# A fused attention and routed-FFN block on one NeuronCore: rotary angles made once, variance offsets folded in, and a tile's sixteen score products on four row groups into four banks

## The chip, the cores and the metric

One core of a Trainium2 chip runs the whole block. TensorE (PE) multiplies; VectorE (DVE), ScalarE (ACT) and GpSimd (POOL) do the rest; SyncE's queue (SP) issues most DMAs, GpSimd's the gathers. Each engine runs its own instructions in the order written, and waits for the others on semaphores. The metric is the device time of one execution in microseconds, as the median of a few runs; smaller is better. TensorE's clock has two levels, 2.4 and 1.2 GHz; the profile shows the granted one as 1.00 and 0.50.

## The reference

```python
x = x + ga * attn(layernorm(x) * (1 + ca) + sa)      # x: (8, 1024, 256); 16 heads of 32
x = x + gb * ffn (layernorm(x) * (1 + cb) + sb)

# attn: q, k softmaxed over the 32 columns of a head, k smeared with its predecessor
attn = tril(einsum('bhid,bhjd->bhij', q, k) * mask)  # mask decays in heads 0..7, is one in 8..15
o    = einsum('bhij,bhjd->bhid', attn / (attn.sum(-1) + eps), v)
out  = layernorm(silu(p) * o @ W_out)

# ffn: the 127 rows of each batch with the largest router weight
sel  = sort(top_k(x @ router_w, 128)[:127])
q, k = rope(heads(rmsnorm(x_sel) @ wq), pos), rope(heads(rmsnorm(x_sel) @ wk), pos)
a    = softmax(q @ k.T / sqrt(hd) + m_sel)           # 16 heads of 16, 127 x 127
x2   = (x_sel + a @ v @ wo) + gelu(rmsnorm(.) @ w1) @ w2
out  = x * (1 - sel_mask), with x2 * w_sel set at sel
```

The rotation of a row depends on its position alone: cos and sin of position times eight fixed frequencies.

## The kernel before, in words

The eight batches of 1024 rows are cut into eight tiles of 128 rows each, 64 tiles t. Causal attention without a softmax over scores is done tile by tile with a carried state. One pass of `slot_work` on every engine is one slot; i is the tile's number in its batch. A slot's TensorE order (lines 816 to 887) is: k of tile t+1 (`project_k`), transposes of q (L828), smeared and transposed keys of t (L804, L811), v and p of t (`project_vp`), the first eight score products (`scores(0)`, L791), transposes of the keys back to rows (L840, into bank 1), q of t+1 (`project_q`, bank 0), transposes of z for t+2 (L719, bank 4), denominators (L777), the other eight scores, the output product of t−1 (L783), the state update U (L867, bank 0), the product with the carried state (L874), the transposed gate (L769) and the sums over values (L884). Scores go to banks 2 and 3 only, r % 2, so the second half waits until VectorE has masked the first half out of them (`probs_a`).

VectorE (lines 1506 to 1580) does both softmaxes' maxima, shifts and sums, the running key sums (L1429, a scan), the gate (L1453), the masks on the scores (L1534, L1550), the reciprocal of the denominators (L1439), the product ogT (L1446) and four layer norms' statistics, each by bn_stats, bn_aggr and an addition of epsilon (`aggregate`, L1364). ScalarE (lines 1142 to 1181) copies accumulators out (qT L1150, ksT L1154, v L1129, k_nat L1164, zT L1108, U L1174, gateT L1178) and does exponents (L1124) and the tanh (L1132). GpSimd does the powers to −1/2 (L531), products and the state (L559 to L611).

The FFN of batch b−1 is cut into parts that run inside the slots of batch b, at places that the table `PART_AT` numbers; `hook(4 * i + n)` runs those of place 4i+n:

```python
PART_AT = {3: ["wf"], 4: ["wbc"], 5: ["rank0"], 6: ["rank1"], 7: ["least"], 8: ["thr"], 9: ["place"], 10: ["index"],
           12: ["index2"], 13: ["gathered"], 14: ["norm"], 15: ["hn"], 16: ["hnT"], 17: ["qkv"], 18: ["rope"], 19: ["mask"],
           20: ["mask_sel", "scores0"], 21: ["scores1"], 22: ["probs0"], 23: ["probs1"], 24: ["values"],
           25: ["foT", "plain", "wo", "hn2"], 26: ["hn2T"], 27: ["w1"], 28: ["with_y1", "gT"], 29: ["w2"]}
```

Each engine has its own hooks in its own order, so a part at place 4i+1 of ScalarE stands between two of ScalarE's steps of tile i, and everything behind it on ScalarE waits until its inputs have come. The last batch's FFN runs after the last slot. In the part `hnT` VectorE turns the 127 selected positions into reduced angles (L1671 to L1684), ScalarE takes their sines (L1213), and in `qkv` VectorE doubles the cosines and negates the sines (L1689, L1690). Places 4i−1 stand at the head of VectorE's slot, places 4i ahead of its gate.

## Time and profile before

| | us |
|---|---|
| runs, median of 3 | 1731.41 (1728.47 to 1738.88) |
| the profiled execution | 1738.86 |
| its span, first to last instruction | 1737.1 |
| PE busy | 1495.8 (86%), 17176 matmuls |
| DVE busy | 1295.6 (75%) |
| POOL busy | 768.0 (44%) |
| ACT busy | 684.9 (39%) |
| mean granted clock of TensorE | 0.875 |

The span has a setup of about 95 us, 64 slots up to 1609 us, and the last FFN behind them. A float32 product shows as two matmul passes, so sixteen score products are 32 rows of the profile. Neighbouring instructions of one kind are merged by the timeline, with their number behind an x; the square brackets give the engine's idle time before and what ended it. A busy share says nothing yet of a bound: an engine can be idle a tenth of the time and still be waited for.

### The profile page before, as it was taken

The page shows a single profiled execution, that of the slowest core. Times are in us where ns is not written, and L with a number is a line of the kernel's source. Part 1 is how long each engine was busy: PE and PEld are TensorE (multiplying, and loading weights), DVE is VectorE, ACT ScalarE, POOL GpSimd, SP SyncE. Part 2 cuts the span into 40 slices and gives each one's busy share as a digit, 9 for nine tenths or more (in the row PEclk, how much of TensorE's full clock was granted, in tenths as well). Part 3 has the DMA queues.
Part 4 walks back from the last instruction along what each step waited for, and adds up shares of the span by engine and source line. Part 5 has one row for each costly group of instructions (what it writes and reads, how often), then busy time and mean ns, then how long its engine had stood idle before and what let it go on. Part 6 is the DMA issues. An engine that isn't in the chain of part 4 may idle for free.

```text
span 1737.1 us, 43357 instructions
## 1 busy us (share of the span) xinstructions
PE 1495.8 (86%) x17176; PEld 1014.0 (58%) x17176; DVE 1295.6 (75%) x3389; ACT 684.9 (39%) x1311; POOL 768.0 (44%) x1125
## 2 busy tenths in 40 slices
PE   3399998999889999899889999899998998899245
PEld 1166666676557665566657665566566666577133
DVE  6589898777987688867987589866887679865431
ACT  2443453434534343434534444343524345342121
POOL 3545655435463355534463354533553344633300
PEclk8699998899988898999898898889989899898556
DMA  6000110100110010100110010100111001100100
GB/s 197 29 8 26 33 45 17 44 14 23 38 38 23 14 48 17 38 17 23 41 35 24 17 47 9 40 23 16 46 18 40 14 23 38 35 14 8 27 13 4
DMA packets 66441, 53.03 MB, mean 31 GB/s; under 512 B 32816, under 2 KB 60096, under 8 KB 66240
## 3 DMA queue, kind: packets, MB, share of 16 engines
q1 hardware_dynamic: 40992, 43.76, 8.0%
q0 software_dynamic: 25248, 6.49, 2.3%
q8 instruction: 137, 2.24, 0.5%
q14 instruction: 64, 0.52, 0.1%
HBM read 32.12 MB, written 17.87 MB: 29 GB/s over the span
## 4 chain that ended last, share of the span: by engine, by line
PE 45%; DVE 23%; POOL 12%; issue 11%; ACT 6%; DMA 1%; SPq 1%; POOLq 0%; DVEq 0%; ACTq 0%
PE ps L783 5%; PE ps L791 5%; PE ps L726 3%; PE ps L728 3%; PE ps L729 3%; PE ps L777 2%; PE ps L804 2%; DVE big L1594 2%; POOL rs L531 2%; DVE qkt L1429 2%; PE ps L1011 2%; PE ps L1023 2%; PE ps L736 2%; PE ps L988 1%; PE ps L874 1%
## 5 line engine op out<-in xcount | busy, mean ns | idle before, releaser
L531 POOL TENSOR_TENSOR rs<-ve,nhalf 128x1 f32<-128x1 f32 x192 | 122.2, 637 | 331.4 <-DVE ve L1364 331.2
L726 PE MATMUL ps<-Whl,zT 128*128 128x512 f16 x512 | 203.0, 396 | 36.0 <-DVE t L1467 19.3
L574 POOL TENSOR_TENSOR gate<-gate,rec 128x512 f32<-128x512 f32 x64 | 67.3, 1052 | 306.9 <-DVE rec L1439 306.7
L728 PE MATMUL ps<-Whl,zT 128*128 128x512 f16 x512 | 202.3, 395 | 0.0
L729 PE MATMUL ps<-Whl,zT 128*128 128x512 f16 x512 | 202.3, 395 | 0.0
L791 PE MATMUL ps<-qkt 32*128 32x128 f32 x2048 | 169.1, 306 | 0.2
L783 PE MATMUL ps<-Wo_s,ogT 128*128 128x256 f32 x512 | 165.1, 479 | 3.8 <-DVE ogT L1446 3.8
L791 PEld LDWEIGHTS ps<-qkt 32*128 32x128 f32 x2048 | 142.4, 207 | 17.1 <-issue 12.0
L1124 ACT ACTIVATE qk_e<-qk_e,w_max 128x512 f32<-128x512 f32 x128 | 91.6, 715 | 116.0 <-DVE qk_e L1408 78.1
L783 PEld LDWEIGHTS ps<-Wo_s,ogT 128*128 128x128 f32 x512 | 119.8, 242 | 30.0 <-DVE ogT L1446 4.1
L1396 DVE TENSOR_REDUCE qk_max<-ps 128x16 f32<-128x512 f32 x128 | 87.5, 684 | 49.5 <-PE ps L736 49.3
L777 PE MATMUL ps<-blocks,qkt 128*128 128x4 f32 x512 | 73.7, 267 | 56.5 <-DVE gate L1453 36.5
L1114 ACT ACTIVATE z<-hbuf,z_shift,rs 128x256 f32<-128x256 f32 x64 | 38.4, 600 | 211.3 <-POOL z_shift L539 211.3
L726 PEld LDWEIGHTS ps<-Whl,zT 128*128 128x128 f16 x512 | 51.2, 100 | 103.2 <-issue 67.6
L777 PEld LDWEIGHTS ps<-blocks,qkt 128*128 128x128 f32 x512 | 70.1, 212 | 62.5 <-POOL qkt L568 34.1
L729 PEld LDWEIGHTS ps<-Whl,zT 128*128 128x128 f16 x512 | 51.8, 101 | 65.6 <-issue 8.9
L568 POOL TENSOR_TENSOR qkt<-qkt 128x512 f32<-128x512 f32 x64 | 82.2, 1285 | 0.0
L1550 DVE TENSOR_TENSOR stage<-ps,mask 128x1024 f32<-128x1024 f32 x64 | 74.8, 1169 | 9.8 <-PE ps L791 9.8
L1429 DVE TENSOR_TENSOR_SCAN qkt<-decay,qkt,ksd 128x128 f32<-128x128 f32 x112 | 65.5, 626 | 22.0 <-ACT ksd L1139 22.0
L1174 ACT ACTIVATE Uc<-ps 128x128 f32<-128x128 f32 x64 | 17.3, 271 | 162.2 <-PE ps L867 162.2
L1534 DVE TENSOR_TENSOR stage<-ps,mask 128x1024 f32<-128x1024 f32 x64 | 77.8, 1216 | 3.1 <-PE ps L791 3.0
L736 PE MATMUL ps<-bias,ones_bf 32*128 32x512 bf16 x256 | 76.4, 394 | 2.8 <-DVE ogT L1446 2.8
(325 smaller groups left out, 3579.7 us busy)
## 6 DMA issues: line engine op xcount, KB each, us to landing
xt<-in_L_attn_x_dram SPq DMA_DIRECT2D x64, 128.0 KB, 3.4
out_dram<-ob SPq DMA_DIRECT2D x64, 128.0 KB, 1.7
x_rows<-x SPq DMA_DIRECT2D x64, 128.0 KB, 2.4
mod_b<-mod_rows SPq DMA_DIRECT2D x8, 640.0 KB, 4.1
mod_f<-mod_rows SPq DMA_DIRECT2D x8, 384.0 KB, 4.8
Wf<-in_L_ffn_w_dram SPq DMA_DIRECT2D x2, 1024.0 KB, 9.4
mod_a<-mod_rows SPq DMA_DIRECT2D x8, 256.0 KB, 3.6
big<-in_L_wmod_dram SPq DMA_DIRECT2D x1, 1536.0 KB
```

What stands on the lines that cost most here:

```text
L531: pool.tensor_tensor(dst, src, nhalf[0:dst.shape[0], :], ALU.pow).then_inc(done, 1)
L568: pool.tensor_tensor(qz, zcum, qT, ALU.mult).then_inc(qz_ready, 1)
L726: pe.matmul(ps[:, bank, :], zT[:, i % 2, 0, c, :], Whl[:, 0, c, nn], start=(first and c == 0), stop=False)
L728: pe.matmul(ps[:, bank, :], zT[:, i % 2, 0, c, :], Whl[:, 1, c, nn], start=False, stop=False)
L729: mm = pe.matmul(ps[:, bank, :], zT[:, i % 2, 1, c, :], Whl[:, 0, c, nn], start=False, stop=(not first and c == DC - 1))
L736: return pe.matmul(ps[:, bank, :], ones_bf[rows, :], bias3[rows, E * n:E * (n + 1)], start=first, stop=not first)
L777: mm = pe.matmul(ps[:, 5, 4 * g:4 * (g + 1)], qz[:, g, :], blocks[:], start=True, stop=True)
L783: mm = pe.matmul(ps[:, 1, 0:D], ogT[:, c, :], Wo_s[:, c, :], start=(c == 0), stop=(c == EC - 1))
L791: mm = pe.matmul(ps[:, 2 + r % 2, g * P:(g + 1) * P], ksT[q, g, :], qT[q, g, :], start=True, stop=True)
L1124: act.activation(rows, rows, ACT.Exp, scale=w_max[:, n:n + 1]).then_inc((q_exp, k_exp)[n], 1)
L1396: step(dve.tensor_reduce(qk_max[:, n, :], ps[:, n, :].rearrange("p (h d) -> p h d", d=HD), AX, ALU.max))
L1429: ins = dve.tensor_tensor_scan(zcum[:, g, :], (decay_1[:, g:g + 1] if g < 2 else ones_f[:, 0:1]).to_broadcast([P, P]), ksd[:, g, :] if g < ...
```

## The change

Three things are changed.

1. **Scores.** All sixteen score products of a tile run together, for each g on four row groups r into banks 2, 3, 1 and 4. Since banks 1 and 4 are needed, the transposes of the keys back to rows go ahead of them into bank 0, the projection of q into bank 0 waits for their copy (`k_nat_ready`), the transposes of z wait for the masks (`probs_b`), and ScalarE's copy of zT stands behind the exponent of q. VectorE does both mask products in a row. Its hooks 4i−1 move behind the shift of k, its hooks 4i behind the masks; TensorE's hooks 4i+1 stand behind the denominators.
2. **Rotations.** The angles of all 4 x 1024 positions are reduced by VectorE in slots 1 to 3 of the first batch (`angles`), ScalarE takes four sines of them in slot 4 (`rotations`), SyncE's queue stores the table to DRAM in slot 7, and each FFN gathers its 127 rows of 32 values from there in place of the positions. The part `hnT` has nothing to do on VectorE, and the part `qkv` begins with the rotation itself.
3. **Statistics.** Each bn_aggr reads a third triple (0, 0, 256 eps) beside the two of bn_stats, so that its variance contains epsilon; the addition behind it goes, and the power reads `mv`. Waits for `var3` and `var4` stand before the steps that read the mean.

```diff
-            def scores(r0):
+            score_bank = (2, 3, 1, 4)
+
+            def scores():
 
                 for g in range(G):
-                    for r in (r0, r0 + 1):
+                    for r in range(4):
                         q = slice(QUAD * r, QUAD * (r + 1))
-                        mm = pe.matmul(ps[:, 2 + r % 2, g * P:(g + 1) * P], ksT[q, g, :], qT[q, g, :],
+                        mm = pe.matmul(ps[:, score_bank[r], g * P:(g + 1) * P], ksT[q, g, :], qT[q, g, :],
                                        start=True, stop=True)
                 return mm
...
                 project_vp(t, i)
                 hook(4 * i)
                 pe.wait_ge(ks_ready, t + 1)
+                after(pe, u_ready, t)
+                for g in range(G):
+                    mm = pe.transpose(ps[:, 0, g * P:(g + 1) * P], ksT[:, g, :], ident[:])
+                mm.then_inc(kb_psum, 1)
                 pe.wait_ge(qT_ready, t + 1)
-                scores(0).then_inc(scores_a, 1)
-
                 pe.wait_ge(k_shifted, t + 2 if more else t + 1)
-                for g in range(G):
-                    mm = pe.transpose(ps[:, 1, g * P:(g + 1) * P], ksT[:, g, :], ident[:])
-                mm.then_inc(kb_psum, 1)
+                pe.wait_ge(v_ready, t + 1)
+                scores().then_inc(scores_done, 1)
                 if more:
+                    pe.wait_ge(k_nat_ready, t + 1)
                     project_q(t + 1, i + 1)
+                denominators(t)
+                hook(4 * i + 1)
+                pe.wait_ge(probs_b, t + 1)
                 if not (last and i >= NT - 2):
-                    pe.wait_ge(v_ready, t + 1)
                     z_transpose(t + 2)
-                denominators(t)
-                pe.wait_ge(probs_a, t + 1)
-                scores(2).then_inc(scores_b, 1)
-                pe.wait_ge(k_nat_ready, t + 1)
-                hook(4 * i + 1)
                 if tail:
                     output(t - 1)
 
+                pe.wait_ge(k_nat_ready, t + 1)
...
@@ ScalarE, slot_work
-                act.activation(k_nat[:], ps[:, 1, :].rearrange("p (g t) -> p g t", g=G), ACT.Copy
+                act.activation(k_nat[:], ps[:, 0, :].rearrange("p (g t) -> p g t", g=G), ACT.Copy
                                ).then_inc(k_nat_ready, 1)
-                if not (last and i >= NT - 2):
-                    z_copy(t + 2, i)
-
                 hook(4 * i + 1)
                 if more:
                     exps(t + 1, 0, 0)
+                if not (last and i >= NT - 2):
+                    z_copy(t + 2, i)
...
+                if first and i == 4:
+                    rotations()
...
+            def rotations():
+
+                act.wait_ge(s["ang_ready"], 1)
+                src = ang.rearrange("p n (j d) -> p n j d", d=8)
+                act.activation(table[:, :, 0, :], src[:, 1], ACT.Sin)
+                act.activation(table[:, :, 1, :], src[:, 1], ACT.Sin)
+                act.activation(table[:, :, 3, :], src[:, 0], ACT.Sin)
+                act.activation(table[:, :, 2, :], src[:, 0], ACT.Sin, scale=-1.0).then_inc(s["trig_ready"], 1)
...
@@ VectorE
                 dve.memset(pad[:], 0.0)
-                link(dve.bn_aggr(mv[:, k, :], bn1[:, n, :]))
-                dve.tensor_scalar(ve[:, k:k + 1], mv[:, k, 1:2], LN_EPS, None, ALU.add).then_inc(ready, 1)
+                dve.bn_aggr(mv[:, k, :], bn1[:, n, :]).then_inc(ready, 1)
...
-                if i > 0:
-                    hook(4 * i - 1)
                 if more:
                     softmax_a(t + 1, 1)
...
                     ln_1b()
+                if i > 0:
+                    hook(4 * i - 1)
                 key_sums(t, i)
-                if first and 3 <= i < 3 + DC:
-                    scale_rest(i - 3)
-                hook(4 * i)
+                if first and 1 <= i < 4:
+                    angles(i - 1)
+                if first and 4 <= i < 4 + DC:
+                    scale_rest(i - 4)
                 gating(t)
 
-                dve.wait_ge(scores_a, t + 1)
+                dve.wait_ge(scores_done, t + 1)
                 after(dve, sums_ready, t)
                 dve.tensor_tensor(probs[:, 0:2].rearrange("p r g i -> p r (g i)"), ps[:, 2:4, :],
                                   mask[:, 0:2].rearrange("p r g i -> p r (g i)"), ALU.mult).then_inc(probs_a, 1)
+                dve.tensor_tensor(probs[:, 2:4].rearrange("p r g i -> p r (g i)"), ps[:, 1:5:3, :],
+                                  mask[:, 2:4].rearrange("p r g i -> p r (g i)"), ALU.mult).then_inc(probs_b, 1)
+                hook(4 * i)
                 if more:
                     softmax_ka(t + 1, (i + 1) % 2)
                     softmax_a(t + 1, 0)
...
-                dve.wait_ge(scores_b, t + 1)
...
+            def angles(n):
+                fl = flink
+                if n == 0:
+                    dve.wait_ge(s["scattered"], 16)
+                    fl(dve.tensor_copy(pos_f[:], pos_i[:]))
+                    fl(dve.tensor_tensor(ang[:, 0, :].rearrange("p (j d) -> p j d", d=8),
...
```

What is moved shows best in slot five, where hooks 20 and 21 (`mask_sel`, `scores0`, `scores1`) stand. On ScalarE, from the copy of the selected mask on, with the semaphores that each waits for; big<-big,smx are the FFN's exponents, and `ss_ready` comes from VectorE. Before, and then changed:

```order
L1188 ACTIVATE msel<-ps 127x127 [waits msel_psum]
L1224 ACTIVATE big<-big,smx 127x127 [waits ss_ready]
L1224 ACTIVATE big<-big,smx 127x127 x7
L1164 ACTIVATE k_nat<-ps 128x512 [waits u_psum,kb_psum]
L1108 ACTIVATE zT<-ps 128x512 [waits vp_proj,zT_psum]
L1224 ACTIVATE big<-big,smx 127x127 [waits ss_ready]
L1224 ACTIVATE big<-big,smx 127x127 x7
L1124 ACTIVATE qk_e<-qk_e,w_max 128x512 [waits q_shifted]
L1174 ACTIVATE Uc<-ps 128x128 [waits state_ready,u_psum]
```
```order
L1209 ACTIVATE msel<-ps 127x127 [waits msel_psum]
L1243 ACTIVATE big<-big,smx 127x127 [waits ss_ready]
L1243 ACTIVATE big<-big,smx 127x127 x7
L1175 ACTIVATE k_nat<-ps 128x512 [waits u_psum,kb_psum]
L1243 ACTIVATE big<-big,smx 127x127 [waits ss_ready]
L1243 ACTIVATE big<-big,smx 127x127 x7
L1135 ACTIVATE qk_e<-qk_e,w_max 128x512 [waits q_shifted]
L1119 ACTIVATE zT<-ps 128x512 [waits vp_proj,zT_psum]
L1184 ACTIVATE Uc<-ps 128x128 [waits state_ready,u_psum]
```

k_nat waits for the same as before, and stands behind the same exponents; zT has moved from behind k_nat to behind q's exponent, past the second eight FFN exponents.

On VectorE, in the same slot, from the first step behind the key sums on; big<-ps,msel are the FFN's scores. Before, and then changed:

```order
L1711 SCALAR_TENSOR_TENSOR big<-ps,msel 127x8x127 [waits s_psum]
L1715 TENSOR_REDUCE smx<-big 127x8 [waits s_used]
L1716 TENSOR_SCALAR smx<-smx 127x8 [waits fdve_links]
L1453 SCALAR_TENSOR_TENSOR gate<-tanh_p,ps 128x512 [waits gateT_psum,tanh_ready]
L1534 TENSOR_TENSOR stage<-ps,mask 128x1024 [waits sums_ready,scores_a]
L1414 TENSOR_REDUCE k_sum<-qk_e 128x16 [waits k_exp]
L1396 TENSOR_REDUCE qk_max<-ps 128x16 [waits q_proj]
L1417 RECIPROCAL k_rec<-k_sum 128x16 [waits dve_links]
L1408 TENSOR_TENSOR qk_e<-ps,qk_max 128x512 [waits qT_psum]
L1420 TENSOR_TENSOR qk_e<-qk_e,k_rec 128x512 [waits dve_links]
L1379 SCALAR_TENSOR_TENSOR hbuf<-xt,mv,mod_a 128x256 [waits z_ready,rstd1,mod_a_loaded]
L1439 RECIPROCAL rec<-ps 128x16 [waits gd_ready,den_psum]
```
```order
L1471 SCALAR_TENSOR_TENSOR gate<-tanh_p,ps 128x512 [waits gateT_psum,tanh_ready]
L1555 TENSOR_TENSOR stage<-ps,mask 128x1024 [waits sums_ready,scores_done]
L1557 TENSOR_TENSOR stage<-ps,mask 128x1024
L1735 SCALAR_TENSOR_TENSOR big<-ps,msel 127x8x127 [waits s_psum]
L1739 TENSOR_REDUCE smx<-big 127x8 [waits s_used]
L1740 TENSOR_SCALAR smx<-smx 127x8 [waits dve_links]
L1432 TENSOR_REDUCE k_sum<-qk_e 128x16 [waits k_exp]
L1414 TENSOR_REDUCE qk_max<-ps 128x16 [waits q_proj]
L1435 RECIPROCAL k_rec<-k_sum 128x16 [waits dve_links]
L1426 TENSOR_TENSOR qk_e<-ps,qk_max 128x512 [waits qT_psum]
L1457 RECIPROCAL rec<-ps 128x16 [waits gd_ready,den_psum,dve_links]
```

The first FFN scores have moved from ahead of the gate to behind both mask products (stage<-ps,mask), and the second mask product from behind the reciprocal rec<-ps, where it was the next row, to behind the first.

On TensorE, in the same slot, from the transposes of the keys on (the projection of q is the six rows ps<-Whl,zT). Before, and then changed:

```order
L791 MATMUL ps<-qkt 128x128 [waits qT_ready,ks_ready]
L791 MATMUL ps<-qkt 128x128 x7
L840 MATMUL ps<-ident,qkt 128x128 [waits k_shifted]
L840 MATMUL ps<-ident,qkt 128x128 x3
L726 MATMUL ps<-Whl,zT 128x512 [waits u_ready,q_shifted,zT_ready]
L728 MATMUL ps<-Whl,zT 128x512
L729 MATMUL ps<-Whl,zT 128x512
L726 MATMUL ps<-Whl,zT 128x512
L728 MATMUL ps<-Whl,zT 128x512
L729 MATMUL ps<-Whl,zT 128x512
L736 MATMUL ps<-bias,ones_bf 128x512
L719 MATMUL ps<-ident,zhl 128x128 [waits zl_ready,zh_ready,v_ready]
```
```order
L848 MATMUL ps<-ident,qkt 128x128 [waits u_ready,ks_ready]
L848 MATMUL ps<-ident,qkt 128x128 x3
L802 MATMUL ps<-qkt 128x128 [waits v_ready,k_shifted,qT_ready]
L802 MATMUL ps<-qkt 128x128 x15
L735 MATMUL ps<-Whl,zT 128x512 [waits q_shifted,u_ready,zT_ready,k_nat_ready]
L737 MATMUL ps<-Whl,zT 128x512
L738 MATMUL ps<-Whl,zT 128x512
L735 MATMUL ps<-Whl,zT 128x512
L737 MATMUL ps<-Whl,zT 128x512
L738 MATMUL ps<-Whl,zT 128x512
L745 MATMUL ps<-bias,ones_bf 128x512
L786 MATMUL ps<-blocks,qkt 128x4 [waits gate_ready,qz_ready]
```

The projection of q, which waited for `u_ready`, `q_shifted` and `zT_ready`, waits for `k_nat_ready` as well.

## Rows read from the trace of the kernel before

**Rows 1.** The page: its head.
```profile
span 1737.1 us, 43357 instructions
```

**Rows 2.** Windows (from:to us, length, busy us and instructions, clock), first batch, fourth batch.
```profile
176.00:238.00 62.00, 61.73 (x861) 41.19 (x859) 56.39 (x145) 25.63 (x49) 35.44 (x54) 1.00 0.09 29
634.00:830.00 196.00, 178.03 (x2148) 121.86 (x2147) 156.45 (x418) 82.95 (x158) 92.48 (x134) 0.93 0.10 29
```

**Rows 3.** Timeline (start us, us, engine, line) of a plain slot: TensorE.
```profile
171.38 1.08 PE L804 MATMUL ps<-stage,qk_e 128*32 128x128 f32 x32
...
175.77 1.16 PE L791 MATMUL ps<-qkt 32*128 32x128 f32 x16
176.86 0.66 PE L840 MATMUL ps<-ident,qkt 128*128 128x128 f32 x4
...
179.06 0.40 PE L719 MATMUL ps<-ident,zhl 128*128 128x128 f16 x4
...
183.25 0.33 PE L867 MATMUL ps<-v_dec,k_nat 128*32 128x32 f32 x16
```

**Rows 4.** Timeline of the same slot: ScalarE.
```profile
176.37 0.68 ACT L1132 ACTIVATE tanh_p<-ps,p_half 128x512 f32<-128x512 f32 x1
177.55 0.60 ACT L1164 ACTIVATE k_nat<-ps 128x512 f32<-128x512 f32 x1 [0.50 <-PE ps L840]
179.49 0.60 ACT L1108 ACTIVATE zT<-ps 128x512 f16<-128x512 f16 x1 [1.34 <-PE ps L719]
180.96 0.72 ACT L1124 ACTIVATE qk_e<-qk_e,w_max 128x512 f32<-128x512 f32 x1 [0.87 <-DVE qk_e L1408]
```

**Rows 5.** Timeline of the same slot: VectorE.
```profile
170.06 0.69 DVE L1446 TENSOR_TENSOR ogT<-ps,gateT 128x512 f32<-128x512 f32 x1
...
177.08 0.69 DVE L1453 SCALAR_TENSOR_TENSOR gate<-tanh_p,ps 128x512 f32<-128x512 f32 x1 [0.23 <-ACT tanh_p L1132]
177.69 1.22 DVE L1534 TENSOR_TENSOR stage<-ps,mask 128x1024 f32<-128x1024 f32 x1
...
180.30 0.63 DVE L1408 TENSOR_TENSOR qk_e<-ps,qk_max 128x512 f32<-128x512 f32 x1
...
187.32 0.68 DVE L1446 TENSOR_TENSOR ogT<-ps,gateT 128x512 f32<-128x512 f32 x1
```

**Rows 6.** Timeline of slot five of the fourth batch: VectorE, ScalarE, TensorE.
```profile
740.90 1.22 DVE L1711 SCALAR_TENSOR_TENSOR big<-ps,msel 127x1016 f32<-127x1016 f32 x1 [2.80 <-PE ps L954]
...
743.60 2.44 ACT L1224 ACTIVATE big<-big,smx 127x127 f32<-127x127 f32 x8 [4.05 <-DVE smx L1716]
...
746.57 1.70 PE L954 MATMUL ps<-qkfT 32*127 32x127 f32 x16
...
750.12 0.33 PE L867 MATMUL ps<-v_dec,k_nat 128*32 128x32 f32 x16
...
756.90 0.98 PE L970 MATMUL ps<-ident,big 127*127 127x127 f32 x3 [2.84 <-ACT big L1230]
```

**Rows 7.** Timeline of slot four of the same batch.
```profile
711.96 0.12 DVE L1671 CAST pos_f<-pos_i 127x1 f32<-127x1 int32 x1
...
713.06 1.28 ACT L1213 ACT_TABLE_LOAD   x1
...
715.47 0.68 DVE L1453 SCALAR_TENSOR_TENSOR gate<-tanh_p,ps 128x512 f32<-128x512 f32 x1
...
716.30 1.84 PE L777 MATMUL ps<-blocks,qkt 128*128 128x4 f32 x8 [3.89 <-DVE gate L1453]
...
721.46 0.90 DVE L1689 COPY cos<-trig 127x8 f32<-127x8 f32 x2
```

**Rows 8.** Windows, behind the wait of slot four.
```profile
716.00:720.00 4.00, 3.70 (x24) 3.57 (x24) 3.97 (x8) 0.00 (x0) 0.00 (x0) 0.50 0.06 25
```

**Rows 9.** DMA issues: the FFN's gather of mask rows, us to landing.
```profile
mrow<-_ffn_attention_mask_dram,idx_m POOLq DMA_INDIRECT x8, 27.0
```

**Rows 10.** Groups by line (busy us, mean ns): the addition of epsilon.
```profile
L1364 DVE TENSOR_SCALAR ve<-mv 128x1 f32<-128x1 f32 x256 | 39.3, 154 | 8.8
```

More of the change, by code:

```diff
@@ L472, in _ @@
             clink(pool.memset(xbase[:], 0.0))
+            for n in range(4):
+                clink(pool.memset(bn1[:, n, 6:8], 0.0))
+                clink(pool.memset(bn1[:, n, 8:9], D * LN_EPS))
+            clink(pool.memset(fbn[:, 6:8], 0.0))
+            clink(pool.memset(fbn[:, 8:9], D * LN_EPS))
             clink(pool.memset(blocks[:], 0.0))
@@ L1542, in slot_work @@
                     sync()
+                invert(t)
+                if more:
                     softmax_kc((i + 1) % 2)
@@ L1796, in _ @@
             tail_f()
-            tail_g(NT - 1)
+            tail_g(B - 1, NT - 1)
             sync()
```

132 lines of the change are left out of this document (64 added, 68 removed).

## The prediction

> **What bounds the kernel now.** I read the span first [rows 1], then stretches of the windows view, then the timeline of one slot of each kind, engine by engine.
>
> A slot is the work of one 128-row tile; its length is the distance between two products ogT (L1446) on VectorE. In the first batch, which carries attention alone, it is 187.32 − 170.06 = 17.26 us [rows 5]. There TensorE is busy for 61.73 of 62 us at a granted clock of 1.00, VectorE for 56.39 [rows 2]. So TensorE bounds a plain slot, and VectorE is close behind. In the other seven batches the feed-forward part (FFN) of the batch before is woven in at places numbered 4i to 4i+3. There 196 us hold 178.03 of TensorE at a clock of 0.93 and 156.45 of VectorE [rows 2]: neither is full, and what decides is who waits for whom in slots two to seven. After the last tile the last FFN runs alone to the end of the span.
>
> **Scores.** Eight of the sixteen score products take from 175.77 to 176.86, 1.09 us; the other eight take as much, 2.18 us a tile. They alternate over two row groups. Sixteen products of the smeared keys, on four column groups, take 1.08 us [rows 3]. I take the sixteen scores on four row groups at 1.1 us, since that is the nearest row with four groups. The ends: 1.1 us if four overlap, 2.18 if no more than two do. TensorE's work per tile falls by 1.1 us, 64 times, 70 us. The Trainium skill (TensorEngine Tiling (Array Packing), section Theoretical Speedup) allows up to four times for a contraction of 32 or less; by that alone the sum would be those 70 us and the kernel would stand near 1661 us. The same page's section PSUM Bottleneck speaks against it: the copying out of the accumulators may become the bound instead. The rows decide between the two.
>
> **A plain slot after the change.** I keep the clock of the slot at 171.38 to 187.32. Projection of v and p ends as now; v is copied by 176.5, tanh ends at 177.05 [rows 4]. TensorE does the transposes of the keys first (0.6 us), waits for v some 0.2 us, and has its scores by 177.6. VectorE gates at 177.08 as now, then does both mask products back to back: one takes 1.22 us [rows 5], and the second one now stands ahead of the softmax of q. So the shift of q, which begins at 180.30 now, begins 1.15 us later and ends near 182.1. Behind it ScalarE does the exponent (0.72) and only then the copy of zT (0.60), which is at 179.49 now, ahead of the exponent [rows 4]. It ends near 183.4. TensorE waits for that copy before the state updates (L867), which start at 183.25 now [rows 3]; its own work up to there (scores 1.1 us shorter) would be over by 182.4. The 1.1 us are given back as a wait of 0.9 us. From L867 on nothing changes. **A plain slot costs +0.1 us**, 15 of them (8, and the slot zero of seven batches) +1.5 us. Bounds: −0.3 and +0.6 a slot, −5 to +9 in all.
>
> **Slot five, the dear one.** ScalarE does the FFN's exponents (L1224, 2.44 us for eight) and after them the copy k_nat. Now they wait for VectorE's FFN scores at 740.90, which stand ahead of the gate [rows 6]. After the change VectorE does those behind both mask products, the mask products wait for the attention's scores, and TensorE waits for k_nat before it projects q, because the keys are now transposed into the bank in which q is projected. Step by step: the FFN's scores on TensorE (L954, 1.7 us from 739.16) end at 740.9; key transposes (0.66) and scores (1.1) 742.6; two mask products 745.0; FFN scores on VectorE (1.22, again 1.22 for the maximum, 0.2) 747.6; exponents 2.44, 750.1; k_nat 0.6, 750.7. TensorE stands still from 742.6 to 750.7, 8 us, in which it now projects and computes denominators. Then: projection of q 1.7 (from 176.86 + 0.66 to 179.06 it is 1.6 [rows 3]), denominators 0.9, the second FFN scores 1.7 [rows 6], 755.0; VectorE's share of them 2.6, 757.6; ScalarE's exponents 2.44, 760.1, and behind these, in order, q's exponent 0.7 and zT 0.6: 761.4. Only now come the state updates, at 750.12 in the profile. The 3.9 us from there to the end of the sums are as now, so the last FFN transposition (L970) starts at 765.3 instead of 756.90 [rows 6], 8.4 us later; it runs slowly now, behind a wait of 2.84 us, and at full clock is 0.7 shorter: **+7.7 us at full clock**. The clock will not be full: after the wait of 3.89 us in slot four the granted clock is 0.50, the lower level of 1.2 GHz, for 716 to 720 [rows 7, 8]. Waits of 8 and of 4 us lie in the new slot; behind each I let 3 us of work take 6, which is +6; a part of it falls into waits. **+13 us**, between +7 and +16, seven times: +91 us.
>
> **Slot four, the gain.** The angles occupy VectorE from 711.96 to the gate at 715.47, 3.5 us, and TensorE waits 3.89 us for that gate. The doubling of the cosines and the negation of the sines cost 1.1 more from 721.46 [rows 7]. Both go. With the wait goes the slow stretch, 1.6 us of lost work in four [rows 8]. That makes 6.2. Against it: VectorE scales hn after the softmax of k rather than before, so TensorE waits for it 1 us longer, and the mask rows, whose gather takes 27.0 us to land [rows 9], are asked for at the end of slot four and can't come earlier. I take **−5.5 us**, between −3.5 and −7, seven times: −38 us. The table of rotations is gathered by the same queue with as many rows as the positions were: nothing.
>
> **The other slots of a batch**: slot one and two are full on VectorE, which loses four additions of 0.15 us a tile [rows 10], and gains waits for the scores: −0.5 together. Slot three hangs on GpSimd's two gathers: 0. Slot six: division and rescaling stand no longer ahead of the gate: −1.3. Slot seven: TensorE waits for k_nat behind ScalarE's copy: +0.9. Sum −0.9, seven times −6 us. In the last FFN, alone, the angles lie beside the projection on TensorE: 0.
>
> **The first batch** pays once: the angles of all 4096 positions, 12 passes of 256 or 512 columns. By 0.69 us for 512 [rows 5] and 0.3 to 0.4 for 256 that is 5.5 us, in slots one to three between the key sums and the gate, where VectorE is on the path. The scaling of FFN weights, which stands there now, moves by a slot. ScalarE's four sines and two table loads (1.28 us each [rows 7]) delay one tile's transposes by some 3 us; a slow stretch costs 1.6. Sum **+10 us**. GpSimd's ten more small memsets lie ahead of everything, beside the loads of the weights: 0.
>
> **The sum.** +1.5 +91 −38 −6 +10 = +58 us. The profiled execution took 1738.86 us, 7.45 above the median of 1731.41. So 1797 for such an execution and **1789 us** beside the median.
>
> **Rivals.**
> *A, the wait in slot five costs nothing and the kernel is faster.* Mechanism: ScalarE passes its FFN exponents early enough that TensorE never waits for k_nat, so that slot four's gain stays. It decides if VectorE reaches the FFN scores by about 741, as now. For it: the exponents have slack now, as q is projected well before k_nat. Against: the order of the instructions. Price: +1.5 −38 −6 +10 = −33 us, 1698 beside the median. If the plain slots also kept their 1.1 us, 1682. Chance 0.13.
> *B, the wait is there but the clock stays at 2.4 GHz behind it.* For it: some waits of 1 us are followed by no slow stretch. Against: none of 4 us is spared. Slot five +7.7, 54 instead of 91: +21, 1752. With slot four at −7, 1742. Chance 0.17.
> *C, four row groups overlap no better than two.* Weights of 128 columns for each group could be what limits the pair. Then scores come 1.1 us later, VectorE's mask products with them, in each slot: +70 us on top, 1859. Against: four column groups run at twice the pair's rate. Chance 0.05.
> My forecast has 0.65; it also takes in that the 0.9 us waits of the plain slots slow the clock there (15 times 1.5 us, +22, 1811).
>
> **The numbers.** 1789 us. The forecast's own range is 1762 to 1822; with B it reaches down to 1742. Range **1742 to 1822**. About 1% (17 us) is what a measurement of this kernel can tell from no change: 1714 to 1749 count as the same. Faster 0.13 (A), same 0.15 (most of B), slower 0.72.
>
> **What would show it.** In the profile after: L802 at about 1.1 us for 32 passes; the copy of zT right behind q's exponent and the state updates on TensorE idle before them; in slot five an idle of TensorE near 8 us ahead of the projection of q, released by k_nat, and a second of 4 us released by zT; the granted clock near 0.5 behind both; a batch longer than 196 us though its slot four is some 5 us shorter. Wrong if slot five is not some 13 us longer, if a plain slot takes 16.2 us, or if a tile's scores take 2.

## The result

The changed kernel takes 1760.81 us (median of 4 runs, 1759.82 to 1768.49), the kernel before 1732.01 us on the same chip (1728.47 to 1738.88). The ratio is **1.017, 95% interval 1.013 to 1.021**: slower by 28.8 us, where 57 were forecast. The profiled execution of the changed kernel took 1761.47 us, next to its median; that of before was the slowest of its kernel's, so the two spans lie only 22.6 us apart.

The page of the changed kernel, its head and four of its groups (line, engine, operation, shapes, count | busy us, mean ns | idle before, and who ended it), against [rows 1]:

```profile
span 1759.7 us, 42997 instructions
...
L735 PE MATMUL ps<-Whl,zT 128*128 128x512 f16 x512 | 208.6, 407 | 101.1 <-ACT k_nat L1175 62.0
L581 POOL TENSOR_TENSOR gate<-gate,rec 128x512 f32<-128x512 f32 x64 | 81.3, 1270 | 352.3 <-DVE rec L1457 352.1
...
L802 PE MATMUL ps<-qkt 32*128 32x128 f32 x2048 | 82.5, 302 | 20.5 <-ACT v L1140 20.0
L1397 DVE SCALAR_TENSOR_TENSOR hbuf<-xt,mv,mod_a 128x256 f32<-128x256 f32 x64 | 77.0, 1203 | 13.8 <-POOL rs L538 12.2
```

The groups of before that answer to the last two:

```profile
L791 PE MATMUL ps<-qkt 32*128 32x128 f32 x2048 | 169.1, 306 | 0.2
L1379 DVE SCALAR_TENSOR_TENSOR hbuf<-xt,mv,mod_a 128x256 f32<-128x256 f32 x64 | 31.6, 494 | 13.5 <-POOL rs L531 11.9 <-DMA mod_a<-mod_rows 1.6
```

All scores are 82.5 us of TensorE's time instead of 169.1. But TensorE now waits 62.0 us for k_nat in front of the projections (L735). Last, a surprise: one product of the layer norm on VectorE takes 1203 ns on average instead of 494.

Windows of a plain slot and of the stretch of the fourth batch, as in [rows 2] (length, busy us of TensorE, its weight loads, VectorE, ScalarE, GpSimd, then the granted clock):

```profile
214.56:232.03 17.47, 16.08 (x254) 10.40 (x253) 15.44 (x37) 7.14 (x14) 10.29 (x17) 1.00 0.16 55
634.00:830.00 196.00, 163.63 (x2035) 109.05 (x2033) 152.08 (x359) 79.12 (x153) 89.66 (x130) 0.92 0.11 28
```

In 196 us TensorE does 163.63 instead of 178.03: its work became less, its waits became more.

**Slot five** is where the time went. Timeline of the fourth batch (start, duration, engine, line; in brackets the idle time before and its releaser), TensorE, then ScalarE, then VectorE, against [rows 6]:

```profile
752.76 1.18 PE L802 MATMUL ps<-qkt 32*128 32x128 f32 x32
761.94 0.61 PE L735 MATMUL ps<-Whl,zT 128*128 128x512 f16 x1 [8.00 <-ACT k_nat L1175]
...
767.99 3.21 PE L792 MATMUL ps<-Wo_s,ogT 128*128 128x256 f32 x8
774.90 0.30 PE L878 MATMUL ps<-v_dec,k_nat 128*32 128x32 f32 x13 [3.70 <-issue]
```

```profile
758.96 2.44 ACT L1243 ACTIVATE big<-big,smx 127x127 f32<-127x127 f32 x8 [8.04 <-DVE smx L1740]
761.31 0.57 ACT L1175 ACTIVATE k_nat<-ps 128x512 f32<-128x512 f32 x1
771.27 2.44 ACT L1243 ACTIVATE big<-big,smx 127x127 f32<-127x127 f32 x8 [9.39 <-DVE smx L1740]
773.62 0.71 ACT L1135 ACTIVATE qk_e<-qk_e,w_max 128x512 f32<-128x512 f32 x1
774.23 0.57 ACT L1119 ACTIVATE zT<-ps 128x512 f16<-128x512 f16 x1
```

```profile
754.00 1.23 DVE L1555 TENSOR_TENSOR stage<-ps,mask 128x1024 f32<-128x1024 f32 x1 [3.23 <-PE ps L802]
755.14 1.22 DVE L1557 TENSOR_TENSOR stage<-ps,mask 128x1024 f32<-128x1024 f32 x1
756.27 1.21 DVE L1735 SCALAR_TENSOR_TENSOR big<-ps,msel 127x1016 f32<-127x1016 f32 x1
757.51 1.21 DVE L1739 TENSOR_REDUCE smx<-big 127x8 f32<-127x1016 f32 x1
```

TensorE has its scores at 753.9 and stands for 8.00 us, until ScalarE has done eight FFN exponents and, behind them, k_nat. The exponents wait for VectorE's FFN scores (big<-ps,msel), which begin only behind the second mask product, and the first mask product waits 3.23 us for TensorE's scores. Then the same happens once more: the copy zT stands last in ScalarE's row, and TensorE waits 3.70 us. The profile gives no engine for that wait ("issue"), yet zT ends at 774.80 and the state updates start at 774.90; in all seven batches they start 0.10 us behind the end of zT.

The clock behind the two waits (windows as above):

```profile
753.90:761.90 8.00, 0.03 (x4) 0.00 (x0) 5.45 (x6) 2.92 (x9) 0.00 (x0) 0.77 0.00 0
761.90:765.20 3.30, 3.26 (x8) 0.89 (x8) 0.00 (x0) 0.00 (x0) 0.00 (x0) 0.52 0.02 5
774.90:780.50 5.60, 5.55 (x108) 4.65 (x108) 0.00 (x0) 1.89 (x4) 0.83 (x3) 0.70 0.01 3
```

The projection of q runs at 0.52, practically the level of 1.2 GHz. The 0.70 behind the second wait is a mixture: from 776 to 778 us the granted clock is 0.50. It is 0.50 from 769 to 771 us too, in the output product, where TensorE has been at work since 761.9.

**All slots.** The distance between the starts of two products ogT (before L1446, after L1464; 64 of them) gives each slot. Difference to the kernel before in us, mean of the seven batches with FFN; the kernels other than "change" are those of the experiments below:

| kernel | slot 0 | 1 | 2 | 3 | 4 | 5 | 6 | 7 | sum |
|---|---|---|---|---|---|---|---|---|---|
| change | -1.0 | +0.6 | +0.4 | -1.8 | -7.0 | +12.5 | -1.7 | +0.1 | +2.1 |
| k_nat first | -1.0 | +0.6 | -0.7 | -0.9 | -7.4 | +6.5 | -2.0 | +0.1 | -4.7 |
| both cured | -1.1 | +0.6 | -0.9 | -0.7 | -7.4 | +0.5 | +0.7 | +0.4 | -7.9 |
| rotations and constant alone | -1.5 | -0.1 | -0.5 | -0.2 | -5.6 | +0.6 | -2.3 | +0.5 | -9.1 |
| the same, additions back | -0.8 | 0.0 | +0.5 | 0.0 | -5.2 | -0.7 | 0.0 | -0.5 | -6.7 |
| order alone | -0.2 | +0.8 | 0.0 | -0.6 | -3.3 | +11.5 | -1.0 | -0.1 | +7.1 |

So the span's 22.6 us are: 2.2 before the first ogT (95.16 to 97.39), 8.0 in the rest of the first batch, seven times 2.1, and 2.3 less behind the last ogT (127.8 to 125.5). One kernel that ran twice had 187.1 and 187.6 us per batch, but a first batch of 134.2 and of 138.2: differences of some us outside the seven batches are not read further.

### The profile page after: what moved, and what is told of

The parts are those of the page before. It is cut to its first block and busy times, and to the rows that moved or that the text cites. A ratio compares the mean times of both kernels' runs of the same rounds, so it can differ in the third digit from the quotient of the medians.

```text
span 1759.7 us, 42997 instructions
## 1 busy us (share of the span) xinstructions
PE 1388.6 (79%) x17176; PEld 917.7 (52%) x17176; DVE 1283.0 (73%) x3017; ACT 666.0 (38%) x1294; POOL 777.5 (44%) x1135
## 5 line engine op out<-in xcount | busy, mean ns | idle before, releaser
L735 PE MATMUL ps<-Whl,zT 128*128 128x512 f16 x512 | 208.6, 407 | 101.1 <-ACT k_nat L1175 62.0
L538 POOL TENSOR_TENSOR rs<-mv,nhalf 128x1 f32<-128x1 f32 x192 | 109.7, 571 | 258.8 <-DVE mv L1382 258.7
L792 PE MATMUL ps<-Wo_s,ogT 128*128 128x256 f32 x512 | 144.4, 432 | 3.8 <-DVE ogT L1464 3.8
L735 PEld LDWEIGHTS ps<-Whl,zT 128*128 128x128 f16 x512 | 51.5, 101 | 181.3 <-issue 77.0
L1555 DVE TENSOR_TENSOR stage<-ps,mask 128x1024 f32<-128x1024 f32 x64 | 78.1, 1221 | 55.8 <-PE ps L802 54.5
L792 PEld LDWEIGHTS ps<-Wo_s,ogT 128*128 128x128 f32 x512 | 104.0, 213 | 18.2 <-DVE ogT L1464 4.0
L802 PE MATMUL ps<-qkt 32*128 32x128 f32 x2048 | 82.5, 302 | 20.5 <-ACT v L1140 20.0
L552 POOL TENSOR_TENSOR zhl<-z,zhl 128x256 f16<-128x256 f32 x64 | 43.1, 674 | 104.7 <-ACT zhl L1129 104.7
L575 POOL TENSOR_TENSOR qkt<-qkt 128x512 f32<-128x512 f32 x64 | 82.5, 1289 | 15.1 <-DVE qkt L1447 15.1
L802 PEld LDWEIGHTS ps<-qkt 32*128 32x128 f32 x2048 | 70.2, 202 | 32.7 <-issue 32.7
L1243 ACT ACTIVATE big<-big,smx 127x127 f32<-127x127 f32 x128 | 39.0, 387 | 127.0 <-DVE smx L1740 127.0
L1397 DVE SCALAR_TENSOR_TENSOR hbuf<-xt,mv,mod_a 128x256 f32<-128x256 f32 x64 | 77.0, 1203 | 13.8 <-POOL rs L538 12.2
L1464 DVE TENSOR_TENSOR ogT<-ps,gateT 128x512 f32<-128x512 f32 x64 | 43.6, 682 | 52.9 <-PE ps L895 52.9
```

The costliest lines, as they stand in the source:

```text
L538: pool.tensor_tensor(dst, src, nhalf[0:dst.shape[0], :], ALU.pow).then_inc(done, 1)
L575: pool.tensor_tensor(qz, zcum, qT, ALU.mult).then_inc(qz_ready, 1)
L735: pe.matmul(ps[:, bank, :], zT[:, i % 2, 0, c, :], Whl[:, 0, c, nn], start=(first and c == 0), stop=False)
L792: mm = pe.matmul(ps[:, 1, 0:D], ogT[:, c, :], Wo_s[:, c, :], start=(c == 0), stop=(c == EC - 1))
L802: mm = pe.matmul(ps[:, score_bank[r], g * P:(g + 1) * P], ksT[q, g, :], qT[q, g, :], start=True, stop=True)
L1397: step(dve.scalar_tensor_tensor(hbuf[:], xt[:, i, :], mv[:, 0, 0:1], mod_a[:, 0, :], ALU.subtract, ALU.mult))
```

## The experiments

Each ratio is to runs of the kernel before made beside the experiment: median 1738.4 us for experiments 1 to 4, 1738.4 for 5 to 8, 1735.3 for 9 and 10, 1732.6 for 11 and 12.

**1. zT ahead of the exponent of q.** In ScalarE's `slot_work`:

```
                 hook(4 * i + 1)
-                if more:
-                    exps(t + 1, 0, 0)
                 if not (last and i >= NT - 2):
                     z_copy(t + 2, i)
+                if more:
+                    exps(t + 1, 0, 0)
```

> The changed kernel, with ScalarE's copy of zT ahead of the exponent of q instead of behind it, in every slot; in slot five it still stands behind the FFN's second exponents. Theory 1 (TensorE's wait before the state updates of a plain slot is for this copy alone): the waits of 0.9 to 1.05 us in plain slots and of 2.8 us in the very first slot go, a plain slot falls from 17.1 to 17.5 us to about 16.4, where VectorE's work (15.7 us by the profile before, and 0.75 more for the layer norm product that now takes 1.26 us) bounds it; slot five gains no more than 0.7 us. Sum about -18 us: 1743. Theory 2 (VectorE's two mask products back to back bound the plain slot by themselves): the wait turns into another of the same length, plain slots stay within 0.3 us, 1755 to 1761.

Measured: 1754.4 us (ratio 1.009, 1.006 to 1.012). TensorE's waits of the plain slot from 214.56 us in the changed kernel; then TensorE's waits, VectorE's and the window of the same slot in this one:

```profile
PE ps L878 <- ACT zT L1119: 1.0, 1, 1.0
PE ps L802 <- ACT v L1140: 0.3, 1, 0.3
```

```profile
PE ps L802 <- ACT v L1140: 0.3, 1, 0.3
PE ps L735 <- DVE t L1486: 0.3, 1, 0.3
```

```profile
DVE qkt L1447 <- ACT ksd L1150: 0.7, 1, 0.7
```

```profile
213.86:230.73 16.87, 16.14 (x253) 10.41 (x252) 15.74 (x37) 7.16 (x14) 10.30 (x17) 1.00 0.17 57
```

The wait for zT is gone, and the slot is 16.87 instead of 17.47 us; its neighbour stays at 17.5. VectorE is busy for 15.74 us and waits once, 0.7 us, for the decayed keys: 0.4 us of the slot are left, and TensorE now waits for VectorE instead (L1486). The wait was what the prediction said, but behind it stood VectorE: between the theories, nearer to the second.

**2. k_nat ahead of the FFN's exponents in slot five.** ScalarE runs the parts of hook 20 around the copy:

```
-                hook(4 * i)
+                hook(4 * i, 0, 1)
                 act.wait_ge(kb_psum, t + 1)
...
                                ).then_inc(k_nat_ready, 1)
+                hook(4 * i, 1)
```

> The changed kernel, with one step moved: in slot five ScalarE copies k_nat between the copy of the mask selection and the FFN's first exponents, instead of behind these. Theory 1 (the 8.0 us in which TensorE stands before the projection of q are ScalarE's order): this wait goes. The wait for zT behind the second exponents then begins earlier and grows from 3.7 to some 6.5 us, since VectorE reaches the second FFN scores near 23 us after the slot's start and the exponents, q's exponent and the copy follow. Slot five 39.4 to 34.1 us, seven times: about 1724. Theory 2 (VectorE's order alone makes slot five long; ScalarE's order only shows it): slot five shortens by 2 us or less, 1747 or more. Theory 3 (the slow clock behind the first wait was a large part): slot five shortens by over 8 us, 1705 or less.

Measured: 1715.7 us (ratio 0.986, 0.982 to 0.991). TensorE's waits in slot five:

```profile
PE ps L878 <- issue: 6.1, 1, 6.1
PE ps L965 <- DVE big L1736: 0.9, 1, 0.9
```

The wait of 8.0 us is gone and the one for zT has grown from 3.7 to 6.1; slot five is 5.9 us shorter. Theory 1, which had 5.3. One copy, moved ahead of eight exponents in ScalarE's row, makes the changed kernel faster than the one before.

**3. Both, and zT ahead of the second exponents.** Edits 1 and 2 together, and in slot five `z_copy` ahead of hook 21.

> Both edits of the two kernels before, and in slot five the copy of zT also ahead of the FFN's second exponents. Theory 1: neither wait of slot five is left; its length becomes that of VectorE's chain (gate, two mask products, FFN scores, softmax, second FFN scores, tail of the tile before), 28.5 us against 39.4, and behind full work the clock stays up; plain slots 16.4. Sum -77 -18: 1666, below the kernel before the change (1732). Theory 2 (the slot then hangs on the FFN scores that VectorE does behind both mask products): slot five stays above 33 us, 1705 or more.

Measured: 1692.0 us (ratio 0.972, 0.967 to 0.977). Slot five is 27.4 us, where 28.5 were expected. But slot six is 2.4 us longer than in the changed kernel, with this wait of TensorE for the copied FFN probabilities (0.2 us there), and plain slots remain at 16.5 to 17.6, where 16.4 was expected:

```profile
PE ps L981 <- ACT big L1252: 3.3, 1, 3.3
```

Both waits were worth 10 us per batch in the batch's sum, not 12: a part is handed to the next slot. Against 1666 some 26 us are missing: slot six costs seven times 2.4 us, and the plain slots give almost none of their 18, while slot five gives 6 more than expected.

**4. Rotations and constant row alone**, with the old `slot_work` of TensorE, ScalarE and VectorE (the cut is against the kernel before):

```
-                if first and 3 <= i < 3 + DC:
-                    scale_rest(i - 3)
+                if first and 1 <= i < 4:
+                    angles(i - 1)
+                if first and 4 <= i < 4 + DC:
+                    scale_rest(i - 4)
```

> One part of the change alone: the order of work, the two groups of scores and the accumulator banks of the kernel before, but the rotations from the table made in the first batch and the epsilon of the variances as a constant row of the statistics. Theory 1 (slot four's -7.0 us is the angles and the wait behind them): slot four -6 to -7, the other FFN slots -1 together (four additions of 0.15 us a tile), first batch +8, last FFN -2: 1732 -50 +6 = 1688. Theory 2 (half of slot four's gain is the new order: division and rescaling no longer ahead of the gate): slot four -3.5, 1732 -30 +6 = 1708.

Measured: 1674.7 us (ratio 0.962, 0.957 to 0.967). Slot four is 5.6 us shorter, and where it waited 3.89 us for the gate [rows 7] TensorE now waits for this alone:

```profile
PE ps L787 <- POOL qkt L576: 1.1, 1, 1.1
```

Theory 1 had 6 to 7 there, theory 2 had 3.5: nearer to theory 1. The other slots together give 3.5 us, where 1 was expected. With two groups of scores and the old order this kernel beats the cured one of experiment 3, whose scores take half as long (1670.9 to 1681.7 us against 1687.9 to 1692.5).

**5. Two row groups at a time**, on the kernel of experiment 3:

```
-                for g in range(G):
-                    for r in range(4):
+                for g, r in [(g, r0 + r1) for r0 in (0, 2) for g in range(G) for r1 in range(2)]:
+                    if True:
```

> The kernel with both waits cured (1692 us), with the sixteen score products issued as two passes of eight, each over two row groups, instead of one over four; the banks and all waits stay. It shows what four row groups give. Theory 1 (four groups overlap fully, and VectorE's mask products wait for the scores): the scores take 2.2 us instead of 1.17, and both mask products start 1.0 us later in every slot: +0.6 to +1.0 us times 63, about 1740. Theory 2 (TensorE has slack and VectorE is behind anyway): within 5 us of 1692. Theory 3 (four groups overlap no better than two, the dear rival of the prediction): the scores last as long as before the edit, no change at all in their duration.

Measured: 1726.3 us, 34 us more than the kernel of experiment 3 (ratio 0.993 against 0.972). The group of the scores in the kernel of experiment 3, and here:

```profile
L802 PE MATMUL ps<-qkt 32*128 32x128 f32 x2048 | 84.4, 307 | 20.6 <-ACT v L1140 20.0
L802 PE MATMUL ps<-qkt 32*128 32x128 f32 x2048 | 114.3, 289 | 20.8 <-ACT v L1140 20.0
```

The slots are 4.2 us longer per batch. A plain tile's scores take 1.72 us here, against 1.17 on four row groups and twice 1.16 in the kernel before. That is less than the 2.2 expected: the first and the last ten of the 32 passes start some 50 to 60 ns apart, but the twelve between them 30 ns apart, near the 27 of four groups, so here the two halves run partly side by side. Four row groups do overlap better than two: the dear rival is out. Once both mask products wait for all scores, the 0.55 us a tile, 35 us for 64 tiles, come back as 34 us of the whole: theory 1, with a smaller slowdown of the scores than it had.

**6. TensorE kept at work** during the two waits of slot five of the changed kernel:

```
+                if i == 5 and not first:
+                    warm(t, 36, False)
                 if more:
                     pe.wait_ge(k_nat_ready, t + 1)
```

and `warm(t, 19, True)` behind `output`; `warm` issues that many products of 512 columns of `Whl` into bank 5.

> The changed kernel (1761 us), with the two waits of TensorE in slot five filled by products that nobody reads: 36 of 512 columns before the projection of q and 19 before the state updates, into the bank of the gate after it has been read. They end before the awaited copies do. Theory 1 (the clock falls behind a wait of TensorE, and that costs here what slow rows show: 1.6 us in the projection of q, 1.3 behind the state updates): the granted clock stays 1.00 through slot five, which goes from 39.4 to some 36.4 us, seven times: 1740. Theory 2 (the slow stretches lie beside waits of TensorE and cost nothing): slot five stays at 39.4 us, 1761. Theory 3 (the clock cost the whole difference of 5.3 us between the price at full clock and the forecast): 34, 1724.

Measured: 1739.9 us, 20.9 less than the changed kernel (ratio 1.002, 1.000 to 1.004). The window of slot five:

```profile
732.67:769.58 36.91, 36.71 (x371) 23.55 (x371) 20.80 (x43) 14.24 (x34) 11.25 (x20) 0.95 0.07 20
```

In the changed kernel the same slot has a granted clock of 0.83. Its mean length is 3.2 us below the changed kernel's: theory 1. That is the least that the slow clock costs, for the second filling lasted too long in three of the seven batches and held the state updates until 0.84 us behind the end of zT, instead of 0.10. And the clock is not full: from 758 to 761 us it is 0.50, though TensorE was busy for 25.20 of the 25.33 us before, at 1.00. A wait of TensorE isn't the only thing that comes ahead of a slow stretch.

**7. The layer norm product ahead of the division**, on the kernel of experiment 3:

```
+                if ahead:
+                    ln_2a(b3, i3)
                 invert(t)
                 if more:
                     softmax_kc((i + 1) % 2)
-                if ahead:
-                    ln_2a(b3, i3)
```

> The kernel with both waits cured (1692 us), with VectorE's first product of the input layer norm ahead of the division of the denominators and the rescaling of k, instead of behind them. In the changed kernel that product takes 1.20 us on average, before it 0.49; it now runs beside GpSimd's product of the gate (1.27 against 1.05). Theory 1 (the two engines slow each other when they run at once, and VectorE bounds these slots): the product is back at 0.49 us and about 0.7 us come back in 40 or more slots: 1664. Theory 2 (the collision only moves to the next instruction of VectorE, or the later division delays TensorE as much): within 6 us of 1692.

Measured: 1672.2 us (ratio 0.964, 0.959 to 0.969), and 1676.3 when it ran again. GpSimd and VectorE in a plain slot of the changed kernel:

```profile
227.06 1.30 POOL L581 TENSOR_TENSOR gate<-gate,rec 128x512 f32<-128x512 f32 x1 [3.85 <-DVE rec L1457]
```

```profile
226.83 0.63 DVE L1438 TENSOR_TENSOR qk_e<-qk_e,k_rec 128x512 f32<-128x512 f32 x1
227.38 1.26 DVE L1397 SCALAR_TENSOR_TENSOR hbuf<-xt,mv,mod_a 128x256 f32<-128x256 f32 x1
```

and in this kernel:

```profile
226.45 1.30 POOL L581 TENSOR_TENSOR gate<-gate,rec 128x512 f32<-128x512 f32 x1 [3.82 <-DVE rec L1460]
```

```profile
225.66 0.47 DVE L1400 SCALAR_TENSOR_TENSOR hbuf<-xt,mv,mod_a 128x256 f32<-128x256 f32 x1
...
226.76 0.42 DVE L1480 BATCH_NORM_STATS2 bn<-ps 128x6 f32<-128x256 f32 x1
227.22 0.81 DVE L1404 SCALAR_TENSOR_TENSOR hbuf<-hbuf,rs,mod_a 128x256 f32<-128x256 f32 x1
```

L1397 ends at 228.64, 0.28 us after GpSimd's product (228.36); it does so in 54 of the 64 tiles. Moved, it takes 0.47; the next product that reads two tensors of SBUF, L1404, has the wait now, and it too ends 0.28 us after GpSimd's (228.03 and 227.75). The statistics L1480, which read PSUM, run beside it unharmed. Theory 1, with a remainder that moved on: 0.33 us where 0.78 were, and in some tiles only (L1404 takes 594 ns on average, against 505 in the kernel of experiment 3). Most of what was won lies in slots six (1.7 us per batch) and seven (0.9); slot one is 0.6 shorter, slot two 0.9 longer.

**8. VectorE's first FFN scores back ahead of the gate**, in slot five of the changed kernel:

```
+                if i == 5:
+                    hook(4 * i)
                 gating(t)
...
-                hook(4 * i)
+                if i != 5:
+                    hook(4 * i)
```

> The changed kernel (1761 us), with VectorE's first FFN scores of slot five back ahead of the gate and the mask products, where they stood before; ScalarE's order is untouched. Theory 1 (the wait of 8.0 us is the sum of both orders; either alone shortens it): VectorE takes the FFN scores when TensorE has them, the exponents end some 4 us earlier, the gate 5 us later; the first wait of TensorE falls from 8.0 to 4 us and slot five from 39.4 to 34.5: 1727. Theory 2 (only ScalarE's order counts, and the gate's delay costs as much as the exponents gain): 1750 or more.

Measured: 1737.2 us, 23.6 less than the changed kernel (ratio 1.000, 0.997 to 1.003); slot five 3.7 us shorter. TensorE's waits in it:

```profile
PE ps L735 <- ACT k_nat L1175: 4.0, 1, 4.0
PE ps L878 <- issue: 2.9, 1, 2.9
```

4.0 as expected: the wait is the sum of two orders, VectorE's and ScalarE's. Slot five was to be 4.9 us shorter. Mending ScalarE's order alone gave 45 us instead of 24 (experiment 2).

**9. The additions back**, on the kernel of experiment 4:

```
-                dve.bn_aggr(mv[:, k, :], bn1[:, n, :]).then_inc(ready, 1)
+                link(dve.bn_aggr(mv[:, k, :], bn1[:, n, :]))
+                dve.tensor_scalar(mv[:, k, 1:2], mv[:, k, 1:2], 0.0, None, ALU.add).then_inc(ready, 1)
```

and likewise in the FFN.

> The kernel with the rotations and the constant row alone (1675 us, the old order of work), with the addition behind each aggregation put back, of zero instead of the epsilon: four of 0.15 us a tile on VectorE and one per FFN. It tells apart what the two halves of that kernel's 9.1 us per batch are; 5.6 of them are slot four's, 3.5 lie in the other slots. Theory 1 (the 3.5 us are the additions: 0.2 us each with the pause behind, on VectorE's path or on the path from a variance to GpSimd's power): about 3 us per batch come back, 1698. Theory 2 (the additions are covered by TensorE's work, and the 3.5 us come from the rotations too): within 5 us of 1675.

Measured: 1703.8 us (ratio 0.982, 0.979 to 0.985), 29 more than without them; by the profiled executions 20. Each batch is 2.4 us longer: slots six +2.3, two +1.0, zero +0.7, four +0.4, one and three +0.3 together, against -1.3 in slot five and -1.0 in slot seven. Slot four keeps its gain. Theory 1, which had 3 us. The additions of epsilon take 39.3 us of VectorE [rows 10]: what they cost the whole is less than that sum, but much of it falls into slots where VectorE isn't full.

**10. The new order alone**, the mirror of experiment 4: the new `slot_work` of the three engines, the four banks and the scores, all else as before.

> The other part of the change alone: the new order, four groups of scores at once and their banks, but angles, sines and additions as in the kernel before. Theory 1 (the parts add up): the change less the part measured alone, 1761 - 1675 = 86 us on top of the kernel before, 1818; slot four 1.4 us shorter than before, slot five 12 longer. Theory 2 (the parts overlap: the new order by itself takes the angles from ahead of the gate, since they now stand behind both mask products, and so has part of slot four's gain): slot four 3 us or more shorter than before, 1800 or less.

Measured: 1791.4 us (ratio 1.033, 1.031 to 1.035). VectorE in slot four:

```profile
736.35 1.21 DVE L1536 TENSOR_TENSOR stage<-ps,mask 128x1024 f32<-128x1024 f32 x1
737.48 0.14 DVE L1671 CAST pos_f<-pos_i 127x1 f32<-127x1 int32 x1
```

The angles stand behind both mask products and no longer ahead of the gate, and slot four is 3.3 us shorter even with them: theory 2. The two parts, +7.1 and -9.1 per batch, would make -2.0; together they make +2.1, since slots four (by 1.9) and six (by 1.6) gain by either part and don't by both.

**11 and 12. No instruction with two SBUF inputs beside GpSimd's product**, on the kernel of experiment 7, which ran again beside it:

```
-                invert(t)
                 if more:
                     softmax_kc((i + 1) % 2)
+                invert(t)
...
                 if tail:
                     tail_a(b1, i1)
+                    sync()
+                    tail_b()
+                    tail_c(b1, i1)
                 if ahead:
                     sync()
                     ln_2b()
+                    ln_2c(b3 * NT + i3)
```

(the old lines of `tail_b`, `ln_2c` and `tail_c` go)

> The kernel of the run with the layer norm product moved (1672 us), with VectorE's order laid so that beside GpSimd's product of the gate stand only instructions of VectorE with at most one tensor input in SBUF: the rescaling of k goes ahead of the division that starts GpSimd, and the statistics, the aggregation and the product of the output layer norm, which read PSUM, go ahead of the second product of the input layer norm, which now takes 0.81 us there instead of 0.48. Theory 1 (two engines can't run at once when VectorE reads two tensors from SBUF and GpSimd reads SBUF; whoever comes second waits): GpSimd's product is back at 1.05 us, the second layer norm product at 0.49, VectorE's slots are 0.3 us shorter where it bounds them: 1662 to 1668. Theory 2 (the later division and the lost interleaving of short instructions cost as much): 1669 to 1676, whatever the two durations do.

> The kernel with the layer norm product moved, once more, beside the last one on the same chip: 1672 us as measured, within 4 us; the two are compared with each other.

Measured: 1682.7 us (ratio 0.971, 0.969 to 0.974) against 1676.3 (0.968, 0.965 to 0.971). GpSimd's product and the second layer norm product here:

```profile
L581 POOL TENSOR_TENSOR gate<-gate,rec 128x512 f32<-128x512 f32 x64 | 67.5, 1054 | 365.0 <-DVE rec L1460 364.8
L1404 DVE SCALAR_TENSOR_TENSOR hbuf<-hbuf,rs,mod_a 128x256 f32<-128x256 f32 x64 | 32.7, 511 | 0.1
```

Both durations came out as worked out, and the time did not: it is no shorter, and beyond the 1669 to 1676 of theory 2 even. So the new order costs at least what it frees. Whether by the later division or by the lost interleaving, no run tells. The fastest kernels remain that of experiment 7 and that of experiment 4, which can't be told apart.

## Why the prediction came out as it did

By its steps:

- **Scores, 1.1 us on four row groups:** 1.17 us. The Trainium skill (TensorEngine Tiling (Array Packing), section Theoretical Speedup) speaks of up to four times; against the two separate halves of the kernel before the trace shows about twice (1.17 against 2 x 1.16), as the nearest row [rows 3] had it. Not all of that is the row groups': in one run on two groups at a time it is 1.72 (experiment 5).
- **Plain slot, +0.1 us with a wait of 0.9 for zT:** 17.1 and 17.5 us where 16.9 and 17.3 were, wait 1.0. Right, yet incomplete: experiment 1 shows that without the wait VectorE would take over. The very first slot has no output projection to cover the copy, and TensorE waits 2.8 us in it; I had left that slot out. The first product ogT comes 2.2 us later (97.39 instead of 95.16), but not shown by this wait: the kernel of experiment 8 has the same wait of 2.8 us and its first ogT at 95.13.
- **Slot five, +13 us:** +12.5, with first waits of 8.0 and 3.7 us where 8 and 4 were forecast. Experiments 2, 3 and 8 show that both waits are the orders named. Its two halves were each off, in opposite directions, and that they met near the forecast is luck: with the waits filled it is +9.3 us at a clock of 0.95 (experiment 6), not 7.7, and the clock costs at least 3.2, some 3.5 with the late fillings counted, where 5.3 were put. Of the 1.3 to 1.6 us more at full clock, the slowed layer norm product, 1.27 us here and ahead of the second FFN scores, can be 0.8 by its duration; no run takes it out of this kernel, and for the rest there is none either.
- **Slot four, -5.5 us:** -7.0. The rotations alone give 5.6 (experiment 4), as counted. What I left out is the order's own share, 3.3 alone and 1.4 on top. Alone, it takes the angles from ahead of the gate (experiment 10). On top, no run shows what it is; the traces show that VectorE waits 2.40 us for TensorE's FFN projection in experiment 4 and 0.29 in the changed kernel. The price I put against it was there: TensorE waits 1.8 us for hn instead of 1.0.
- **The other slots, -0.9 us per batch, and slot zero +0.1:** -3.3 together. **This step failed most**, 18 us in seven batches. I had priced the additions of epsilon by their 0.15 us [rows 10], and only in slots one and two; in slots zero, three, six and seven they stood at nothing. They stand between a variance and GpSimd's power, and experiment 9 prices them, in the old order, at 2.4 us per batch: 3.2 in these six slots together, less 0.9 in slots four and five. Slot zero was forecast at +0.1 and is -1.0 (0.7 by the additions); slots two and three together are -1.3 (1.2 by the additions). Slot one is +0.6, and experiment 7 takes 0.6 out of it: there the slowed layer norm product, which the forecast did not have, eats the gain.
- **First batch, +10 us:** +8.0, and +6.3 by the rotations alone, each known to some 4 us only. The angles took 8.3 us of VectorE, not 5.5. **GpSimd's memsets, 0:** nothing is seen of them. **Last FFN, 0:** 2.3 us less, about what two executions can differ by.
- **Beside the median:** I took 7.45 us off, the distance of the profiled execution of before; the changed kernel's profiled execution lay 0.7 above its median. That puts 7 us back.

From the 58 us forecast for a profiled execution to the 22.6 of the spans: 10.6 by slot four, 17.7 by the other slots, 3.9 by slot five, 0.6 by the first batch with its start, 2.3 by the end. The median of 1760.8 us lies just below where the forecast's own range began (1762), inside the one that rival B widened. Rival A fell with the wait of 8.0 us. Rival B (1752) comes nearer in time than the 1789, but its mechanism fell: the clock was 0.52 behind the wait. Rival C is out by the duration and by experiment 5.

That the change is slower is, in one sentence: the orders of instructions on VectorE and on ScalarE, which is busy for 38% of the span, put 12 us of waiting into one slot of eight, and took back more than what the rotations and the constant row alone would have given, 57 to 64 us.

## What to carry to other kernels

When a buffer is handed on sooner, look which copy frees it, and walk that copying engine's row upwards: everything ahead of the copy is now in the way of the bounding engine, however idle the copier is. Measure the parts of a change apart: here one part was worth -64 us and the other +56. Price a short instruction in a chain between two engines in every slot where it stands, also where its engine seems to have slack: 256 additions of 0.15 us cost 20 to 29 us.

## What was not expected of the hardware

**VectorE and GpSimd exclude each other.** A product of VectorE with two SBUF inputs that meets GpSimd's product of the gate ends 0.28 us after it, in both places where it was put (experiment 7), and GpSimd's, when it begins under such a product, takes 1.27 instead of 1.05 us; with no such pair side by side both are near their own durations, 1.054 and 0.511 us on average (experiment 11). The Trainium skill (SBUF — State Buffer, section SBUF: two separate sides) has this as an exclusive lock on a shared pair of ports, held for a whole instruction, which a VectorE instruction with two SBUF inputs needs against a GpSimd one that reads SBUF. The traces agree, also in that the statistics from PSUM ran beside GpSimd at 0.42 us. Freed of most of it, the kernel of experiment 3 became 16 to 20 us faster.

**Work that nobody reads buys the clock.** 55 products in two waits per batch raised the granted clock of slot five from 0.83 to 0.95 and saved 3.2 us each time.
